# Reordering the second layer's block: adds tile by tile, later constants and scatters, a split load

## The diff under test

The gathers of unit 0 count on one semaphore per tile, and VectorE adds each tile's three answers when that tile's gathers have landed (`add_first`). GpSimd makes its constants between the gathers of unit 0 and those of unit 1, and VectorE's waits for the constants and for the setup loads move from ahead of the slots to their first users. From slot 8 on, `scatter` stands behind the last masks of the slot. In `experts_one` the first expert's slots come in five loads, one per tile, each with its own semaphore.

```diff
@@ layer_one, GpSimd
-                        bass.IndirectOffsetOnAxis(ap=gidx0[:, u, i, k:k + 1], axis=0)).then_inc(gathered[u % 2], 16)
+                        bass.IndirectOffsetOnAxis(ap=gidx0[:, u, i, k:k + 1], axis=0))\
+                        .then_inc(gathered[u % 2] if u else first_in[i], 16)
...
-            for u in range(2):
-                for i in range(NT):
-                    gather(u, i)
+            for i in range(NT):
+                gather(0, i)
             pool.memset(own_head[:], 1.0).then_inc(pads, 1)
...
             pool.iota(token[:], [[CH, UNITS], [P, NT]], base=0, channel_multiplier=1,
                       allow_small_or_imprecise_dtypes=True).then_inc(pads, 1)
+            for i in range(NT):
+                gather(1, i)
             pool.wait_ge(setup, 16 * NSETUP)
...
-                if last:
+                if last and t < UNITS:
                     scatter(t - 3)
...
                 if held:
                     select(t - 1, 3)
+                if last and t >= UNITS:
+                    scatter(t - 3)
@@ layer_one, VectorE
-                    dve.wait_ge(gathered[u % 2], 16 * NT * K0 * (u // 2 + 1))
+                    dve.wait_ge(gathered[u % 2], 16 * NT * K0 * ((u + 1) // 2))
...
+            def add_first():
+                dve.wait_ge(y_in[0], 16)
+                for i in range(NT):
+                    dve.wait_ge(first_in[i], 16 * K0)
+                    for k in range(K0):
+                        if k:
+                            dve.wait_ge(added, K0 * i + k)
+                        dve.scalar_tensor_tensor(out=y[0][:, i, :], in0=ans[0][:, i, k, :],
+                                                 scalar=gate0[:, 0, i, k:k + 1], in1=y[0][:, i, :],
+                                                 op0=ALU.mult, op1=ALU.add).then_inc(added, 1)
...
             def keep_state(u, n):
...
+                dve.wait_ge(pads, 4)
...
             def choose(u):
+                dve.wait_ge(setup, 16 * NSETUP)
...
-            dve.wait_ge(setup, 16 * NSETUP)
-            dve.wait_ge(pads, 4)
...
-                if soon:
+                if t < 0:
+                    add_first()
+                elif soon:
                     add_answers(t + 1, 0)
...
-                if soon:
+                if soon and t >= 0:
                     add_answers(t + 1, 1)
...
-                if soon:
+                if soon and t >= 0:
                     add_answers(t + 1, 2)
@@ experts_one, SyncE
-            for e in range(NBUF):
+            for i in range(TL):
+                src = dram["slots1"].rearrange("(e n q) d -> e q n d", e=E, q=P)[0, i]
+                sp.dma_start(xs[0][:, i, :], src).then_inc(first_in[i], 16)
+            for e in range(1, NBUF):
                 load_slots(e)
@@ experts_one, TensorE
-                if i == 0:
-                    pe.wait_ge(x_in[p], 16 * (j + 1))
+                if n < TL:
+                    pe.wait_ge(first_in[i], 16)
+                elif i == 0:
+                    pe.wait_ge(x_in[p], 16 * (j + (p > 0)))
@@ experts_one, VectorE
             def place(e):
...
+                if e == 0:
+                    for i in range(TL):
+                        dve.wait_ge(first_in[i], 16)
```

More of the change, by code:

```diff
@@ L1353, in layer_one @@
         gathered = [st.sem(f"gathered{p}") for p in range(2)]
+        first_in = [st.sem(f"first_in{i}") for i in range(NT)]
         strips_in = st.sem("strips_in")
@@ L2062, in experts_one @@
         ps_y = [st.ps(f"ps_y{t}", [P, D]) for t in range(2)]
+        first_in = [st.sem(f"first_in{i}") for i in range(TL)]
         x_in = [st.sem(f"x_in{p}") for p in range(NBUF)]
@@ L2075, in load_slots @@
                 sp.dma_start(xs[e % NBUF][:], src).then_inc(x_in[e % NBUF], 16)
-            for e in range(NBUF):
+            for i in range(TL):
+                src = dram["slots1"].rearrange("(e n q) d -> e n q d", e=E, q=P)[0, i]
+                sp.dma_start(xs[0][:, i, :], src).then_inc(first_in[i], 16)
+            for e in range(1, NBUF):
                 load_slots(e)
```

## The computation

```python
# first layer's experts: 3 of 64, gathered back per token
out = zeros_like(xf).at[tok].add(y[fe, pos] * (fg * valid))
x = _layernorm(x + out)
# second layer: causal linear attention, 16 heads, phi = elu + 1
S = S + phi_k[..., :, None] * v[..., None, :];  z = z + phi_k
out = (phi_q @ S) / (sum(phi_q * z) + EPS) @ Wo.T + bo
x = _layernorm(x + out)
# second layer's experts: 2 of 8, capacity 640, slots in order of the tokens
buf[e, pos] = x_flat;  h = gelu(buf @ w1 + b1);  out = h @ w2 + b2
x = _layernorm(x + sum_k(gate_k * out[e_k, pos_k]))
```

## The kernel as it stood

| what | value |
|---|---|
| time, median of 3 runs | 2123.13 us (2110.59 to 2127.68) |
| profiled execution: its time, its span | 2113.33 us, 2111.5 us |
| PE busy | 1768.2 us (84%) |
| DVE busy | 923.8 us (44%) |
| ACT busy | 823.4 us (39%) |
| POOL busy | 510.3 us (24%) |

### Its profile

The page is one execution under the profiler, slowest core; times in us unless marked ns, Lnnn a source line. Parts: engine busy times, 40 slices in busy tenths (PEclk is TensorE's granted clock), DMA queues, the critical chain, the costliest instruction groups (busy, mean ns, idle before and its releaser), DMA issues. The chain is left out here.

```text
span 2111.5 us, 36625 instructions
## 1 busy us (share of the span) xinstructions
PE 1768.2 (84%) x13152; PEld 1285.7 (61%) x13152; DVE 923.8 (44%) x2658; ACT 823.4 (39%) x1757; POOL 510.3 (24%) x581
## 2 busy tenths in 40 slices
PE   6699998989899854999999994488888854999991
PEld 4344444444444343999999993366666644999991
DVE  2576568768888760111111111477666441111114
ACT  4255546545555621333333331344444321333333
POOL 5112112421431432000000003464652322222220
PEclk9899999999999976999999997699889876999996
DMA  5886555653463215999999995333443205433115
GB/s 169 185 181 157 130 132 112 154 108 51 90 108 51 81 52 180 362 345 343 345 345 342 342 344 184 78 78 79 106 91 48 35 23 177 104 107 76 18 18 167
DMA packets 249034, 321.90 MB, mean 152 GB/s; under 512 B 21886, under 2 KB 216628, under 8 KB 245184
## 3 DMA queue, kind: packets, MB, share of 16 engines
q1 hardware_dynamic: 230848, 291.64, 49.3%
q0 software_dynamic: 18048, 28.45, 6.2%
HBM read 239.78 MB, written 82.21 MB: 152 GB/s over the span
## 5 line engine op out<-in xcount | busy, mean ns | idle before, releaser
L808 ACT ACTIVATE a_prob<-a_ps 128x1024 f32<-128x1024 f32 (+3 forms) x384 | 297.4, 812 | 235.8 <-PE a_ps L670 232.8
L946 DVE TENSOR_REDUCE a_mpart<-a_aux 128x1 f32<-128x512 f32 (+3 forms) x432 | 270.7, 662 | 37.3 <-PE a_aux L648 19.6
L645 PE MATMUL a_aux<-a_kop,a_qop 96*128 96x512 bf16 (+3 forms) x768 | 230.8, 337 | 47.3 <-DMA a_val<-s_values 16.7
L1242 ACT ACTIVATE e_hT<-e_ps_h,ew_b 128x128 f32<-128x128 f32 x512 | 146.3, 369 | 311.1 <-PE e_ps_h L1218 311.1
L1751 POOL DMA_INDIRECT m_ans<-s_answers,k_gidx x96 | 92.2, 960 | 518.5 <-POOLq L2278 485.1
L645 PEld LDWEIGHTS a_aux<-a_kop,a_qop 96*128 96x128 bf16 x768 | 75.5, 98 | 220.3 <-issue 88.5
L670 PE MATMUL a_ps<-a_qop,a_kop 98*128 98x512 bf16 (+3 forms) x768 | 185.4, 330 | 12.1 <-DMA a_qop<-a_mrow 9.8
L876 POOL TENSOR_SCALAR_AFFINE_SELECT a_prob<-a_prob 128x512 f32<-128x512 f32 x128 | 82.3, 643 | 421.9 <-ACT a_prob L808 421.7
L1218 PE MATMUL e_ps_h<-e_xT,e_w 128*128 128x128 f32 x1536 | 179.4, 275 | 0.0
L1218 PEld LDWEIGHTS e_ps_h<-e_xT,e_w 128*128 128x128 f32 x1536 | 175.4, 192 | 0.1
L1194 PE MATMUL e_ps_y<-e_w,e_hT 128*128 128x256 f32 x768 | 173.5, 379 | 0.0
(11 more groups left out here) (258 smaller groups left out, 2768.3 us busy)
## 6 DMA issues: line engine op xcount, KB each, us to landing
e_w<-w SPq DMA_DIRECT2D x96, 1024.0 KB, 8.4
ew_w<-w SPq DMA_DIRECT2D x36, 1024.0 KB, 8.1
a_qop<-s_qparts SPq DMA_DIRECT2D x96, 128.0 KB, 6.9
a_kop<-s_kparts SPq DMA_DIRECT2D x96, 128.0 KB, 7.5
f_w<-w SPq DMA_DIRECT2D x12, 1024.0 KB, 7.9
a_val<-s_values SPq DMA_DIRECT2D x16, 512.0 KB, 11.6
s_slots<-a_empty SPq DMA_DIRECT2D x8, 1024.0 KB, 15.5
e_xs<-s_slots SPq DMA_DIRECT2D x64, 128.0 KB, 7.0
```

The source lines that it names most:

```text
L645: mm = pe.matmul(dst, qop[p][0:KR, q // QT, h0 + h, (q % QT) * P:(q % QT + 1) * P], kop[p][0:KR, h0 + h, k0:k0 + kn], start=True, stop=not ...
L808: act.activation(prob[:, n % 4, 2 * u:2 * u + 2, 0:wd], ps_2[u][:, :, 0:wd], ACT.Exp, scale=DK ** -0.5).then_inc(exped, 1)
L946: aux.empty(dve.tensor_reduce(dst, ps[:, 0:nh * kn].rearrange("p (h k) -> p h k", h=nh), AX.X, ALU.max), ("p1", s, i))
L1242: act.activation(hT[t][:, f, :], ps_h[t][f // 4][:, f % 4, :], ACT.Gelu, bias=b1[:, e, f:f + 1]).then_inc(gelu_done, 1)
```

## Expected

The prediction saw different bounds in three places: TensorE without work at the second layer's block start, idle for a mask in slot 8, and awaiting the experts' first load. 14 + 9.5 + 1.5 = 25 us off 2123 gave 2098 us, range 2086 to 2111.

## Measured

Change in run time: -1.0%.

| | before | changed |
|---|---|---|
| median | 2118.36 us (2110.59 to 2127.68, 4 runs) | 2097.01 us (2093.64 to 2099.32, 4 runs) |
| profiled execution, time and span | 2113.33, 2111.5 us | 2097.03, 2095.2 us |

The ratio is 0.9896, with a 95% interval of 0.9848 to 0.9944: about 21 us faster. The kernel before ran 36 times in all beside the kernels of this document, with a median of 2116.4 us; against that the gain is 19 us.

The account below looks back on a forecast made before the run.

Parts of the forecast that it names:

- the sum of 25: Whole kernel: 14 us from the block's start, 9.5 from slot 8's scatters and 1.5 from the experts' start, off 2123 us.
- The late scatters: Block's eighth slot: scatters not needed ahead of the masks; moving them removes TensorE's 9.41 us idle, counted as 9.5 us.
- The split load: Start of the experts: a fifth of the load should land 1 to 2 us earlier, counted as 1.5 us.
- The prediction's first step: Second layer's block start: adds stand behind GpSimd's constants after all 24 gathers; scaling moves from 1333.74 to about 1319, 15 us.
- One step inside: Unit 0's adds: gathers land near 1312 with nine adds already done; three adds (1.3 us) and moments (4.8 us) remain.
- Little given back: Unit 1's gathers start 1 us later, its adds wait only during the first projection; 14 of 15 us counted.
- The step that what comes before the experts moves the end: Experts: those after the first keep TensorE busy, so time gained before them moves the end; no size of its own.
- The prediction's way to a slower kernel: Early unit 0 outruns later gathers, adds stop projections, clock drops: 30 us back, 2128; chances within 1% 0.30, slower 0.03.

## Afterwards

### Why the prediction was right in its result, and where its steps were not

The time was forecast at 2098 us, within 2086 to 2111; it is 2097.01, against 2118.36 before in the same comparison. That the two lie 1 us apart is in part luck. The forecast took 25 us off a first median of 2123.13 (3 runs), but over all 36 runs the kernel before has a median of 2116.4 us, so the base was 7 us too high; and the sum of 25 was 4 to 6 us too large.

The main cause of the gain is the earlier start of the second layer's block. The early adds alone (first unit's adds tile by tile, constants ahead of the second unit's gathers, later waits for them) took 2105.31 us against 2115.77 of the kernel before beside them (ratio 0.9945, 0.9922 to 0.9968), some 10 of the 19 to 21 us. With the start alone put back, the changed kernel's 2097.0 us became 2106.0; with the first unit held up by 8.5 us it became 2103.6, 6.6 more. The late scatters come second: alone they took 2111.65 us (ratio 0.9967, 0.9945 to 0.9989). The order of the two holds within one comparison: ten runs without the early start took 2102.07 to 2118.95 us, four without the late scatters 2093.89 to 2101.99. The split load is worth about 3 us in the traces and was not seen in the times.

The traces agree. From the block's first gather to the experts' first work on TensorE the kernel before took 480.4 us, the early adds alone 469.2, the late scatters alone 475.6 and the whole change 462.7.

A slot, below, is one step of the block's pipeline: slot t begins with the first turn (transpose) of unit t of 512 tokens on TensorE. Step by step:

- **The prediction's first step: the constants, not the gathers, hold the first adds.** Right: the scaling moved from 40.7 to 26.1 us behind the first gather, 14.6 us for the 15 forecast. (GpSimd makes the constants earlier, and VectorE waits for them later.) One step inside missed. (Its terms, a landing near 1312 us, 1.3 and 4.8, add up to 1318.1 and not to the 1319 that it gave; on the clock of the kernel before the scaling now stands at 1319.2.) The prediction had nine of the twelve adds done when the last gathers land, and three left (1.3 us). Only the first tile's three ran early (1303.35); the other nine ran in one row from 1311.50, 4.69 us, since the second tile's gathers came no sooner. The adds ended at 1316.19 all the same. The last tile's gathers had landed by about 1314.6 at the latest (an estimate: six of the nine adds after 1311.50); all twelve adds behind that point, 5.09 us as in the kernel before, would have ended by 1319.7. So adding tile by tile brought at most 3.5 of the 14.6 us, by this estimate, and the constants' new place with VectorE's later waits the rest; these were not run apart.
- **"Little given back": of the 15 us the prediction counted 14 to the end.** This is the term that was probably too large: 9 to 10.5 us reach the end by the medians, 10 to 11 from the first gather to the experts in the traces, and 12 to 14 by the ratios to the kernel before. From unit 0's first turn on TensorE to unit 7's, the three profiled kernels with the late start took 297.0, 297.2 and 303.2 us; the five with an earlier start 299.5 to 310.7 us, on average 4.6 more (303.7 against 299.1). These are single executions and their ranges overlap, so the 4.6 is not clear of the spread. Part of it repeats in the first slot (slot 0), which took 20.3 to 21.6 us with the late start and 21.7 to 22.5 with the earlier one, 1.4 more on average. In the four kernels with the full early start a row of four adds of unit 1 there took 3.26 to 3.40 us instead of 1.66, beside GpSimd's own adds (3.38 to 3.57 us instead of 2.77); in the other four kernels the two did not overlap. Unit 1's adds also wait 6.98 us for their gathers, but VectorE had nothing else ready. For the rest the trace names no new wait of that size: the same products run longer, at a lower granted clock.
- **The late scatters, behind the slot's last masks instead of ahead of them: counted at 9.5 us, the length of the wait that they take out.** The wait of 9.41 us for a mask is gone in every kernel with late scatters. What it is worth is not that number: slots 8 and 9 took 62.9 to 63.0 us in all three profiled kernels with early scatters, and 48.8, 51.5, 51.8, 52.6 and 57.9 us in the five with late ones. TensorE's granted clock in slot 8 ran from 0.73 (in the 57.9) to 0.95 (in the 48.8). In the times the part shows as 4 us alone, 2 when taken out of the whole and 11 on top of the early adds (2105.31 to 2094.42 us, from two comparisons, both with a single load). The runs of one kernel lie 6 to 18 us apart, so its share is not settled more closely.
- **The split load: counted at 1.5 us.** It is 3 us in the traces: the stretch from unit 7's router turn to the experts' first turn is 33.1 to 34.2 us in the four kernels with one load, 31.0 to 31.4 in the four with five. From the first load's issue to the experts' first turn it is 2.2 us in the changed kernel, for a tile of 135 KB, and 4.9 in the kernel before, for all 676 KB with a second such load issued right behind. The Trainium skill ("DMA: Bandwidth & Descriptors", section "Anatomy of one DMA — SWDGE (gpsimd) path") fits a transfer on GpSimd's path by a fixed 2.0 us and its bytes at 436 GB/s on top. SyncE issues these loads, so the fit is only a rough estimate here: 2.3 us for the tile, near the measured 2.2, and 3.6 for the single load, where the measured 4.9 decides. In the times the gain could not be seen: with one load again the kernel took 2094.42 us, below the changed kernel's 2097.0.
- **The step that what comes before the experts moves the end.** Right: from their first turn to the end all eight profiled executions took 337.0 to 339.9 us.
- **The prediction's way to a slower kernel** was a lower clock and waits for later gathers, at 30 us. Both occurred, but at 4.6 us on average between the profiles, and that the early start causes the lower clock is not shown.

The pair of profiles before and after would have led to a wrong answer. In it the start's lead shrinks from 14.6 to 0.9 us by unit 7's first turn, 339.06 us behind the first gather. Three more kernels with the same early start, and the same instructions up to slot 8, had unit 7 start at 328.5, 330.5 and 332.1 us. What stays open is why the changed kernel's profiled execution met the lower clock more often there (242.2 us for slots 2 to 6, against 231.1 to 231.5 with the same instructions), and whether it does so in most of its runs; only one execution of each kernel has a profile.

### What to carry to other kernels

Where an engine runs its instructions in order, look for cheap instructions that stand behind slow ones for no reason of data: four small instructions for constants, behind twelve gathers of another unit, held a start at which TensorE had nothing to do. Moving them, with the waits for them, brought most of 14.6 us. Price a removed wait by the stretch it stands in and not by its length: 9.4 us of idle was worth 5 to 14 us in the profiles, with the clock that TensorE then got, and 2 to 11 us in the times. Where a program's slots repeat, compare their lengths and clocks over several kernels before explaining a lead that fades between one pair of profiles.

### What the runs showed of the hardware

TensorE's clock changed between its two levels within a slot although the waits between its products were short. Near the end of slot 2 both kernels' products had just slowed down, behind waits of 1.61 and 1.4 us. Then, in the kernel before:

```profile
1438.54 0.63 PE L1500 MATMUL m_aux<-c_ident,m_o_sb 128*128 128x128 f32 x4 [0.80 <-ACT m_o_sb L1678]
1439.00 1.06 PE L1484 MATMUL m_aux<-m_phi,m_state 128*128 128x128 f32 x8
1439.99 1.08 PE L1492 MATMUL m_aux<-m_att,m_vpad 128*32 128x128 f32 x32
```

and the same work in the changed kernel, behind an idle time of the same 0.80 us:

```profile
1430.06 1.09 PE L1501 MATMUL m_aux<-c_ident,m_o_sb 128*128 128x128 f32 x4 [0.80 <-ACT m_o_sb L1679]
1430.94 1.92 PE L1485 MATMUL m_aux<-m_phi,m_state 128*128 128x128 f32 x8
1432.79 1.94 PE L1493 MATMUL m_aux<-m_att,m_vpad 128*32 128x128 f32 x32
```

1.92 is 1.8 times 1.06 us and 1.94 is 1.8 times 1.08, near the factor of 2 between the two levels, 2.4 and 1.2 GHz. The kernel before was back at the higher level there, the changed kernel was not yet. The Trainium skill ("TensorE: Matmul & The Clock Gate", section "What's actually happening") says that the gate has these two states, and that how many products run slow at a kernel's start varies from run to run. The traces agree on the two levels, and here the slow share differs in the middle of a kernel too (231.1 and 242.2 us for slots 2 to 6 with the same instructions).

The spread of the times goes with it: of the twelve runs with the late scatters alone, the fastest, 2103.29 us, had a mean granted clock of 0.928 and the slowest, 2117.3 us, 0.920.

Adds of VectorE and GpSimd on the tile `y` took longer where the two ran side by side: in the changed kernel's first slot VectorE's four took 3.34 us (from 1333.07) and GpSimd's 3.57 (from 1333.41). In the kernel before, where GpSimd's (from 1337.98) were done before VectorE's began (1344.74), they took 1.66 and 2.77 us.
